# Graph attention on eight cores: the float16 probabilities are copied from SBUF instead of computed from PSUM, and the adjacency masks are staged in two slots instead of one

## The chip, the cores and the metric

The program runs on one Trainium2 chip, on all 8 of its cores. The time is that of the slowest core, in microseconds (us) on the device. Every core computes its own share and no core waits for another in the part that is changed.

## What is computed

The input is `x` (4096 x 128) and a 0/1 matrix `adj` (4096 x 4096). Four blocks follow each other, each with a layer norm ahead and a residual sum behind. The third block, the one that the change touches, is a masked attention over the graph with 2 heads of 64:

```
q = (x @ Wq).reshape(N, HEADS, DH)
k = (x @ Wk).reshape(N, HEADS, DH)
v = (x @ Wv).reshape(N, HEADS, DV)
scores = jnp.einsum('nhd,mhd->hnm', q * SCALE, k)
scores = jnp.where(adj[None, :, :] > 0, scores, NEG_INF)
attn = jax.nn.softmax(scores, axis=-1)
sat = jnp.einsum('hnm,mhd->nhd', attn, v).reshape(N, V_DIM)
out = jnp.concatenate([sat[:SIZE_U] @ weightr, sat[SIZE_U:] @ weightd], axis=0)
return jax.nn.leaky_relu(out + bias, negative_slope=0.01)
```

## The kernel before

The program runs its blocks one after the other: a first graph attention (GAT), a mixture of experts (MoE), the graph attention of the change (`stage_graph_attention`), a self attention and a feed-forward part. Nothing of one block overlaps with the next, apart from loads and the masks of the first chunk of queries, which are made during the MoE.

The graph attention works on 8 chunks of 512 queries. For each chunk and each of the 2 heads it goes over 32 tiles of 128 keys, so a chunk has 64 **units** and the stage has 512. The unit numbered n does the following.

- TensorE makes the scores of 128 keys x 512 queries in one of the two PSUM banks of `ga_pt` (bank n % 2): one matmul at L1344, one at L1346 and four small ones at L1349 that add the mask, turned, from `ga_nm`.
- ScalarE takes the exponential twice from that bank: in float32 to `ga_probs` (4 slots, L1253), and again in float16 to `ga_probs_hi` (7 slots, L1256). The semaphore `probs` counts the first, `highs` the second.
- GpSimd (L1095) or, for every third unit after the first chunk, VectorE (L1174) subtracts the two and gives the float16 rest, `ga_probs_lo`.
- TensorE multiplies the values with the high part (L1359, three units later). The "tails" (L1372, L1374, L1375) multiply with the rest; they are issued in batches of three or four units.

Since there are two banks, the scores of unit n may be written only when unit n-2 has been read. The lines ahead of L1344 in `scores` say so: TensorE waits for `probs` and for `highs` to count n-1.

Beside this runs the preparation of the next chunk: for 16 pieces of 128 queries x 1024 keys, SyncE loads a piece of `adj` (int32, 512 KB) into the staging tile `ga_adj`, VectorE turns it into a mask in bf16 (`to_mask`, L608), TensorE computes the scores of the piece for both heads into the two banks of `ga_pm` (L1300, L1301), and VectorE takes their masked maximum (L1114, to `ga_junk` and `ga_mx`). The maximum is subtracted in the scores through extra rows of `qB` and `kB`. The masks have two tiles, `NM[0]` and `NM[1]`, which the chunks use in turn.

In the graph attention `ga_adj` has one slot: SyncE may load piece n when piece n-1 has been converted (the wait in `read_adj`). During the MoE, when the masks of chunk 0 are made, there are four slots.

Queries that have no neighbour at all ("lone") get the mean of all values: VectorE writes a row `lone` (L1132) and TensorE adds `sumV` times that row (L1400).

The order of all engines' work comes from one list, `schedule()`, in which each step has a place in units: the scores of unit u at u, its values at u + 3.4, the subtraction at u + 1.3. A batch of tails stands about every 3.6 units (`step`), and with it the scores for two maxima; in the last chunk, which prepares nothing, a batch stands every 4 units. In chunk 0 the places are others, since head 1 of its own maxima is still to be done: from unit 31 on, pieces of chunk 1 follow each other at 2.55 units (`31.2 + 2.55 * (q - 4)`).

Of the kernel before, what the change touches and what calls it, by code (L numbers as in the profile page):

```python
# [26 lines left out]
CW = CT * P  # L27
# [542 lines left out]
class Graph:  # L570
# [2 lines left out]
    QW = N // 4  # L573
    QN = 4 * CT
    AS = 4

    def __init__(self, k, ctx):
        self.A = k.sb(ctx, "ga_adj", [P, self.QW], I32)
        self.NM0 = k.sb(ctx, "ga_nm0", [P, CT, N], BF16)
        self.adj_in = [k.sem(f"ga_adj_in{s}") for s in range(self.AS)]  # L580
        self.converted = k.sem("ga_converted")

    def stage_first(self, k, ctx):

        A2 = k.sb(ctx, "ga_adj2", [P, self.AS - 1, self.QW], I32)
        self.staged = [self.A[:]] + [A2[:, i] for i in range(self.AS - 1)]

    def read_adj(self, sp, adj, n):

        c, q = divmod(n, self.QN)  # L590
        t, w = q // 4, q % 4
        slot = n % self.AS if n < self.QN else 0
        if n >= self.QN:
            sp.wait_ge(self.converted, n)
        elif n >= self.AS:
            sp.wait_ge(self.converted, n + 1 - self.AS)
        tile = self.staged[slot] if n < self.QN else self.A[:]
        sp.dma_start(tile, adj[(c * CT + t) * P:(c * CT + t + 1) * P, w * self.QW:(w + 1) * self.QW]).then_inc(self.adj_in[slot], 16)

    def to_mask(self, dve, n, masks):  # L600

        q = n % self.QN
        t, w = q // 4, q % 4
        slot = n % self.AS if n < self.QN else 0
        uses = n // self.AS + 1 if n < self.QN else self.QN // self.AS + n - self.QN + 1
        tile = self.staged[slot] if n < self.QN else self.A[:]
        dve.wait_ge(self.adj_in[slot], 16 * uses)
        dve.tensor_scalar(masks[:, t, w * self.QW:(w + 1) * self.QW], tile, 0.0, -BIG, ALU.is_le, ALU.mult).then_inc(self.converted, 1)  # L608

# [321 lines left out]
def stage_graph_attention(k, gm, a):  # L931
# [9 lines left out]
    TAIL = 3.3  # L941
    U = H * NT
    KB = DH + 2
    BR = 96 + 1
    POOL_EVERY = 3
    PP = 4
    FILLED = 8
    with ExitStack() as ctx:
        qA = k.sb(ctx, "ga_qA", [P, H, N], F16)
        kA = k.sb(ctx, "ga_kA", [P, H, N], F16)  # L950
        qB = k.sb(ctx, "ga_qB", [KB, H, N], F16)
        kB = k.sb(ctx, "ga_kB", [KB, H, N], F16)
        V = k.sb(ctx, "ga_V", [P, NT, H, 2 * DH + 1], F16)
        sumV = k.sb(ctx, "ga_sumV", [1, H, DH + 1], F32)
        We = k.sb(ctx, "ga_We", [BR, 2, H, D + 1], F32)
        We2 = k.sb(ctx, "ga_We2", [P, 2, H, D + 1], F32)
        bias = k.sb(ctx, "ga_bias", [P, D], F32)
# [1 line left out]
        Pr = k.sb(ctx, "ga_probs", [P, PSL, CW], F32)  # L959
        Ph = k.sb(ctx, "ga_probs_hi", [P, HSL, CW], F16)  # L960
# [4 lines left out]
        ms = k.sb(ctx, "ga_ms", [P, H, CT, 2], F16)  # L965
        uA = k.sb(ctx, "ga_uA", [P, CW], F32)
        uB = k.sb(ctx, "ga_uB", [BR, CW], F32)
        lone = k.sb(ctx, "ga_lone", [1, 2, CW], F32)
        rd = k.sb(ctx, "ga_rd", [P, CT], F32)
        Z = k.sb(ctx, "ga_Z", [P, 2, CT, D], F32)  # L970

# [5 lines left out]
        sums = spare[0:1, 2 * H * P + D:2 * H * P + D + H * (2 * DH + 1)].rearrange("p (h o) -> p h o", h=H)  # L977
        ones_row = uA[0:2].bitcast(F16)[:, 0:CW]
        one16 = V[:, 0, 0, 2 * DH:2 * DH + 1]

# [3 lines left out]
        vsum, vsum_ok = k.sem("ga_vsum"), k.sem("ga_vsum_ok")  # L984
# [19 lines left out]
        with ExitStack() as ps_ctx:  # L1004
            pm = k.ps(ps_ctx, "ga_pm", [P, 2, QW])
            pt = k.ps(ps_ctx, "ga_pt", [P, 2, CW])
# [67 lines left out]
            with nc.Block() as block:  # L1074
# [23 lines left out]
                def _(dve):  # L1098
# [77 lines left out]
                    def low_item(n):  # L1176

                        bank = banks[n % PP]
                        if n < len(units):
                            h, s, c = units[n]  # L1180
                            cols = slice(c * CW, (c + 1) * CW)
                            dve.wait_ge(his, 2 * (n + 1))
                            if s == 0:
                                dve.scalar_tensor_tensor(out=qB[0:DH, h, cols], in0=bank[0:DH], scalar=DH ** -0.5,
                                                         in1=qA[0:DH, h, cols], op0=ALU.mult, op1=ALU.subtract).then_inc(los, 1)
                            else:
                                dve.tensor_tensor(kA[0:DH, h, cols], bank[0:DH], kB[0:DH, h, cols], ALU.subtract).then_inc(los, 1)
                        elif n < ITEMS:
                            c = n - len(units)
                            tiles = slice(c * CT, (c + 1) * CT)  # L1190
                            dve.wait_ge(vhigh, c + 1)
                            dve.tensor_tensor(V[:, tiles, :, 0:DH], bank.rearrange("p (t h d) -> p t h d", t=CT, h=H),
                                              V[:, tiles, :, DH:2 * DH], ALU.subtract).then_inc(vmoved, 1)
                        else:
                            dve.wait_ge(vmoved, NC)
                            dve.memset(poB[0:BR], 0.0).then_inc(moved_b, 1)
                            dve.wait_ge(vsum, 1)
                            dve.tensor_copy(sums, bank[0:1, 0:H * (2 * DH + 1)].rearrange("p (h o) -> p h o", h=H)).then_inc(vsum_ok, 1)
                            dve.wait_ge(vsum_ok, 1)
                            dve.tensor_copy(sumV[:], sums[:, :, DH:2 * DH + 1]).then_inc(vsum_ok, 1)  # L1200
# [24 lines left out]
                @block.scalar  # L1225
                def _(act):
                    def item(n):

                        bank = banks[n % PP]
                        if n < len(units):  # L1230
                            h, s, c = units[n]
                            cols = slice(c * CW, (c + 1) * CW)
                            act.wait_ge(projected, n + 1)
                            if s == 0:
                                nc.scalar.activation(qA[:, h, cols], bank, ACT.Copy, scale=DH ** -0.5).then_inc(his, 2)
                            else:
                                nc.scalar.activation(kA[DH:P, h, cols], bank[DH:P], ACT.Copy).then_inc(his, 1)
                                nc.scalar.activation(kB[0:DH, h, cols], bank[0:DH], ACT.Copy).then_inc(his, 1)
                        elif n < ITEMS:
                            c = n - len(units)  # L1240
                            act.wait_ge(vals, c + 1)
                            nc.scalar.activation(V[:, c * CT:(c + 1) * CT, :, DH:2 * DH], bank.rearrange("p (t h d) -> p t h d", t=CT, h=H),
                                                 ACT.Copy).then_inc(vhigh, 1)

                    for what, c, i in plan:
                        if what == "item":
                            item(i)
                        elif what == "scores":
# [12 lines left out]
                @block.tensor
                def _(pe):
# [881 lines left out]
```

## Time and profile before

| what | us |
|---|---|
| median of 3 runs (1892.28 to 1896.3) | 1892.85 |
| the profiled execution, its own time | 1888.14 |
| span of its slowest core (core 2), first to last instruction | 1886.0 |
| TensorE busy in the span | 1635.6 (87%) |
| VectorE busy | 1478.0 (78%) |
| ScalarE busy | 1057.5 (56%) |
| GpSimd busy | 1044.4 (55%) |

All rows below are of core 2, the slowest of this execution, and their times are counted from the start of its span. The graph attention's units run from 651.9 us to about 1433 us. Busy TensorE time holds a modelled end of each matmul, so that matmuls which follow each other every 0.22 us have 0.38 us each in the rows and overlap.

### The profile page before, as it was taken

The page shows a single profiled execution, that of the slowest core. Times are in us where ns is not written, and L with a number is a line of the kernel's source. Part 1 is how long each engine was busy: PE and PEld are TensorE (multiplying, and loading weights), DVE is VectorE, ACT ScalarE, POOL GpSimd, SP SyncE. Part 2 cuts the span into 40 slices and gives each one's busy share as a digit, 9 for nine tenths or more (in the row PEclk, how much of TensorE's full clock was granted, in tenths as well). Part 3 has the DMA queues.
Part 4 walks back from the last instruction along what each step waited for, and adds up shares of the span by engine and source line. Part 5 has one row for each costly group of instructions (what it writes and reads, how often), then busy time and mean ns, then how long its engine had stood idle before and what let it go on. Part 6 is the DMA issues. An engine that isn't in the chain of part 4 may idle for free. (4 is left out here: it accounts for less than half of the span.)

```text
span 1886.0 us, 36644 instructions; the slowest of 8 cores (1875.4 to 1886.0 us)
## 1 busy us (share of the span) xinstructions
PE 1635.6 (87%) x13628; PEld 1030.9 (55%) x13628; DVE 1478.0 (78%) x2772; ACT 1057.5 (56%) x1903; POOL 1044.4 (55%) x877
## 2 busy tenths in 40 slices
PE   3688889887997898899999999999997789999982
PEld 3588888887544443444444444444444356666661
DVE  4599999997677876888787888788624688888865
ACT  0154444454585565676766767677785545444441
POOL 0288888885441175555555555555553356666660
PEclk9999988999898999999999999999998889999995
DMA  6656666621131013232323232323000400000000
GB/s 197 207 168 180 179 179 179 176 61 28 63 105 36 12 54 105 80 101 79 91 79 101 71 102 76 102 79 101 24 1 29 110 1 1 1 1 1 1 1 10
DMA packets 49958, 149.66 MB, mean 79 GB/s; under 512 B 10197, under 2 KB 14357, under 8 KB 49654
## 3 DMA queue, kind: packets, MB, share of 16 engines
q1 hardware_dynamic: 49206, 145.75, 26.1%
q8 instruction: 109, 1.79, 0.4%
q0 software_dynamic: 576, 1.57, 0.3%
q14 instruction: 67, 0.55, 0.1%
HBM read 141.86 MB, written 0.26 MB: 75 GB/s over the span
## 5 line engine op out<-in xcount | busy, mean ns | idle before, releaser
L1095 POOL TENSOR_TENSOR ga_probs_lo<-ga_probs,ga_probs_hi 128x512 f16<-128x512 f32 x363 | 439.5, 1225 | 393.7 <-ACT ga_probs_hi L1256 392.6
L1253 ACT ACTIVATE ga_probs<-ga_pt 128x512 f32<-128x512 f32 x512 | 306.7, 599 | 227.5 <-PE ga_pt L1349 224.7
L370 POOL TENSOR_TENSOR gat_logits<-gat_logits,gat_nm 128x512 f32<-128x512 f32 x240 | 313.0, 1338 | 102.7 <-DVE gat_logits L409 102.7
L1114 DVE CUSTOM_DVE_ANT_0 ga_junk<-ga_pm,ga_nm 128x1024 bf16<-128x1024 f32 x256 | 311.5, 1217 | 39.2 <-PE ga_pm L1301 34.0
L512 PE MATMUL gat_po<-gat_V,gat_probs 128*128 128x129 f32 x2048 | 287.3, 293 | 36.7 <-ACT gat_probs L469 36.7
L1256 ACT ACTIVATE ga_probs_hi<-ga_pt 128x512 f16<-128x512 f32 x512 | 306.3, 598 | 0.9 <-PE ga_poB L1375 0.9
L1651 POOL TENSOR_TENSOR sa_probs_lo<-sa_probs 128x1024 f16<-128x1024 f32 (+2 forms) x192 | 216.8, 1142 | 126.0 <-ACT sa_probs L1777 125.5
L512 PEld LDWEIGHTS gat_po<-gat_V,gat_probs 128*128 128x128 f32 x2048 | 257.5, 202 | 48.6 <-ACT gat_probs L469 44.8
L469 ACT ACTIVATE gat_probs<-gat_logits,gat_f2s 128x512 f32<-128x512 f32 x256 | 181.0, 721 | 182.0 <-POOL gat_logits L370 131.0
L1777 ACT ACTIVATE sa_probs<-sa_pt 128x1024 f32<-128x1024 f32 (+15 forms) x256 | 159.6, 624 | 178.5 <-PE sa_pt L1722 177.0
L1349 PEld LDWEIGHTS ga_pt<-identb,ga_nm 128*128 128x128 bf16 x2048 | 158.4, 97 | 123.1 <-issue 1.1
L1344 PE MATMUL ga_pt<-ga_qA,ga_kA 128*128 128x512 f16 x512 | 195.2, 381 | 15.5 <-ACT ga_probs_hi L1256 14.2
L1349 PE MATMUL ga_pt<-identb,ga_nm 128*128 128x128 bf16 x2048 | 198.4, 218 | 0.0
L1359 PE MATMUL ga_poA<-ga_probs_hi,ga_V 128*128 128x512 f16 x512 | 195.2, 382 | 0.7 <-ACT ga_probs_hi L1256 0.5
L1346 PE MATMUL ga_pt<-ga_qB,ga_kB 66*128 66x512 f16 x512 | 195.5, 382 | 0.0
L409 DVE SCALAR_TENSOR_TENSOR gat_logits<-gat_pr,gat_f2s,gat_rows 128x512 f32<-128x512 f32 x256 | 178.8, 738 | 3.2 <-ACT gat_rows L461 2.0
L1174 DVE TENSOR_TENSOR ga_probs_lo<-ga_probs,ga_probs_hi 128x512 f16<-128x512 f32 x149 | 122.1, 820 | 67.4 <-ACT ga_probs_hi L1256 66.2
L608 DVE TENSOR_SCALAR ga_nm<-ga_adj 128x1024 bf16<-128x1024 int32 x128 | 117.7, 925 | 59.8 <-DMA ga_adj<-in_adj 47.6
L566 DVE TENSOR_SCALAR gat_nm<-gat_adj 128x1024 bf16<-128x1024 int32 x128 | 147.4, 1154 | 20.8 <-DMA gat_adj<-in_adjT 20.8
L1372 PE MATMUL ga_poB<-ga_probs_lo,ga_V 128*32 128x512 f16 x1024 | 138.1, 382 | 5.7 <-DVE ga_probs_lo L1174 4.4
L1794 DVE TENSOR_REDUCE sa_mx<-sa_pm 128x1 f32<-128x512 f32 x192 | 127.5, 687 | 10.8 <-PE sa_pm L1705 7.6
L1705 PE MATMUL sa_pm<-sa_KS,sa_QS 96*128 96x512 f16 x320 | 126.2, 397 | 10.7 <-PEq L1491 7.5
(347 smaller groups left out, 2936.5 us busy)
## 6 DMA issues: line engine op xcount, KB each, us to landing
gat_adj<-in_adjT SPq DMA_DIRECT2D x128, 512.0 KB, 3.7
ga_adj<-in_adj SPq DMA_DIRECT2D x128, 512.0 KB, 3.8
in2T<-in_inlayer2T SPq DMA_DIRECT2D x1, 2048.0 KB, 11.0
sa_KS<-sa_khi SPq DMA_DIRECT2D x16, 128.0 KB
sa_QS<-sa_qhi POOLq DMA_DIRECT2D x8, 128.0 KB, 3.9
sa_KS<-sa_klo SPq DMA_DIRECT2D x8, 128.0 KB
sa_causA<-in_causal_rows SPq DMA_DIRECT2D x1, 512.0 KB
sa_QS<-sa_qlo POOLq DMA_DIRECT2D x4, 128.0 KB, 4.2
```

The lines of the kernel that those rows point to most:

```text
L370: pool.tensor_tensor(L[:, u % LS], L[:, u % LS], NM[:, c % 2, j], ALU.add).then_inc(masked_pool, 1)
L469: nc.scalar.activation(Pr[:, u % PSL], L[:, u % LS], ACT.Exp, bias=g.f2s[:, 0, j:j + 1]).then_inc(probs, 1)
L512: mm = nc.tensor.matmul(po[:, c % 2, t, 0:D + 1], Pr[:, u % PSL, t * P:(t + 1) * P], g.V[:, j, :], start=(j == 0 and t % 2 == 0), stop=Fal ...
L1095: pool.tensor_tensor(Pl[:, n % HSL], Pr[:, n % PSL], Ph[:, n % HSL], ALU.subtract).then_inc(lows_pool, 1)
L1114: dve.tensor_tensor_reduce(junk[:], pm[:, i % 2], NM[c % 2][:, q // 4, keys], 1.0, -2 * BIG, ALU.add, ALU.max, mx[:, c % 2, h, q // 4, q % ...
L1253: nc.scalar.activation(Pr[:, n % PSL], pt[:, n % 2], ACT.Exp).then_inc(probs, 1)
L1256: nc.scalar.activation(Ph[:, n % HSL], pt[:, n % 2], ACT.Exp).then_inc(highs, 1)
L1344: nc.tensor.matmul(pt[:, n % 2], kA[:, h, j * P:(j + 1) * P], qA[:, h, queries], start=True, stop=False, skip_group_check=True)
L1346: nc.tensor.matmul(pt[:, n % 2], kB[:, h, j * P:(j + 1) * P], qB[:, h, queries], start=False, stop=False, skip_group_check=True)
L1349: mm = nc.tensor.matmul(pt[:, n % 2, t * P:(t + 1) * P], NM[c % 2][:, t, j * P:(j + 1) * P], k.identb[:], start=False, stop=(t == CT - 1), ...
L1359: nc.tensor.matmul(poA[:], V[:, j, h, 0:2 * DH], Ph[:, n % HSL], start=(j == 0), stop=(j == NT - 1), skip_group_check=True)
L1651: eng.tensor_tensor(Pl[:, u % PSL, :, o:OWN], Pr[:, u % PSL, :, o:OWN], high(u, o), ALU.subtract).then_inc(done, 1)
```

## The change

It has two parts, and a third that makes room for the second.

- ScalarE's second instruction of a unit no longer takes the exponential of the PSUM bank. It copies `ga_probs` (float32, SBUF) to `ga_probs_hi` (float16), after a wait for its own first instruction. TensorE no longer waits for `highs` before it writes a bank.
- `ga_adj` has two slots in the graph attention (`KEPT = 2`), used in turn, and SyncE may load piece n when piece n-2 has been converted. In the MoE there are still four slots.
- For the 4 KB of the second slot, the rows `lone`, `sumV` and `sums` lose their own tiles. They lie on partition 96 of `qB`, `kB` and the spare tile, which are made 97 partitions high.

No instruction is added, removed or moved on any engine. Cut to its core:

```diff
     AS = 4
+    KEPT = 2
-        self.A = k.sb(ctx, "ga_adj", [P, self.QW], I32)
+        self.A = k.sb(ctx, "ga_adj", [P, self.KEPT, self.QW], I32)
...
-        slot = n % self.AS if n < self.QN else 0
+        slot = n % self.AS if n < self.QN else n % self.KEPT
         if n >= self.QN:
-            sp.wait_ge(self.converted, n)
+            sp.wait_ge(self.converted, n + 1 - self.KEPT)
...
-        uses = n // self.AS + 1 if n < self.QN else self.QN // self.AS + n - self.QN + 1
+        uses = n // self.AS + 1 if n < self.QN else self.QN // self.AS + (n - self.QN) // self.KEPT + 1
...
-        qB = k.sb(ctx, "ga_qB", [KB, H, N], F16)
-        kB = k.sb(ctx, "ga_kB", [KB, H, N], F16)
+        qB = k.sb(ctx, "ga_qB", [ROW + 1, H, N], F16)
+        kB = k.sb(ctx, "ga_kB", [ROW + 1, H, N], F16)
-        sumV = k.sb(ctx, "ga_sumV", [1, H, DH + 1], F32)
-        lone = k.sb(ctx, "ga_lone", [1, 2, CW], F32)
+        lone = qB[ROW:ROW + 1, 0].bitcast(F32)[:, 0:2 * CW].rearrange("p (i n) -> p i n", i=2)
+        sumV = kB[ROW:ROW + 1, 0].bitcast(F32)[:, 0:H * (DH + 1)].rearrange("p (h o) -> p h o", h=H)
...
                             if n >= HSL:
                                 act.wait_ge(used, n + 1 - HSL)
-                            nc.scalar.activation(Ph[:, n % HSL], pt[:, n % 2], ACT.Exp).then_inc(highs, 1)
+                            act.wait_ge(probs, n + 1)
+                            nc.scalar.activation(Ph[:, n % HSL], Pr[:, n % PSL], ACT.Copy).then_inc(highs, 1)
...
                         if n >= 2:
                             pe.wait_ge(probs, n - 1)
-                            pe.wait_ge(highs, n - 1)
```

## Rows read from the trace of the kernel before

**Rows 1.** Engines by stretch: chunk 0, chunks 1 to 6, chunk 7.

```profile
core 2: us, PE busy (x) PEld busy (x) DVE busy (x) ACT busy (x) POOL busy (x), PEclk, DMA share, GB/s
652.00:765.00 113.00, 97.58 (x817) 45.17 (x818) 84.72 (x136) 67.00 (x128) 74.33 (x63) 0.98 0.26 75
765.00:862.00 97.00, 92.38 (x813) 43.67 (x812) 77.70 (x125) 67.61 (x130) 54.66 (x44) 1.00 0.30 88
...
1251.00:1347.00 96.00, 93.14 (x821) 44.28 (x819) 78.33 (x127) 67.87 (x131) 51.63 (x44) 1.00 0.28 84
1347.00:1431.50 84.50, 82.03 (x729) 41.61 (x728) 22.88 (x35) 67.19 (x130) 48.66 (x43) 1.00 0.00 1
```

**Rows 2.** Instructions in order of time, one batch of four units in chunk 7.

```profile
1381.45 0.38 PE L1344 MATMUL ga_pt<-ga_qA,ga_kA 128*128 128x512 f16 x1
...
1382.31 0.60 ACT L1253 ACTIVATE ga_probs<-ga_pt 128x512 f32<-128x512 f32 x1 [0.87 <-PE ga_pt L1349]
1382.32 0.38 PE L1344 MATMUL ga_pt<-ga_qA,ga_kA 128*128 128x512 f16 x1
...
1382.80 0.59 ACT L1256 ACTIVATE ga_probs_hi<-ga_pt 128x512 f16<-128x512 f32 x1
...
1383.28 0.60 ACT L1253 ACTIVATE ga_probs<-ga_pt 128x512 f32<-128x512 f32 x1
...
1383.54 0.38 PE L1344 MATMUL ga_pt<-ga_qA,ga_kA 128*128 128x512 f16 x1 [0.18 <-ACT ga_probs_hi L1256]
...
1383.76 0.62 ACT L1256 ACTIVATE ga_probs_hi<-ga_pt 128x512 f16<-128x512 f32 x1
...
1384.52 0.38 PE L1344 MATMUL ga_pt<-ga_qA,ga_kA 128*128 128x512 f16 x1
...
1386.47 0.38 PE L1344 MATMUL ga_pt<-ga_qA,ga_kA 128*128 128x512 f16 x1
```

**Rows 3.** Waits of 652 to 1435 us: in total, times, longest.

```profile
DVE ga_nm L608 <- DMA ga_adj<-in_adj: 47.6, 43, 2.4
...
PE ga_pm L1300 <- DVE ga_mx L1114: 16.4, 18, 1.8
...
PE ga_pt L1344 <- ACT ga_probs_hi L1256: 14.2, 81, 0.2
```

**Rows 4.** ScalarE's groups: busy, mean ns | idle before.

```profile
L1253 ACT ACTIVATE ga_probs<-ga_pt 128x512 f32<-128x512 f32 x512 | 306.7, 599 | 227.5 <-PE ga_pt L1349 224.7
L1256 ACT ACTIVATE ga_probs_hi<-ga_pt 128x512 f16<-128x512 f32 x512 | 306.3, 598 | 0.9 <-PE ga_poB L1375 0.9
...
L1586 ACT ACTIVATE sa_Vb<-sa_rest 128x512 bf16<-128x512 f32 x8 | 5.1, 643 | 1.7 <-DVE sa_Vh L1612 1.7
...
L1581 ACT ACTIVATE sa_Vb<-sa_pv 128x512 bf16<-128x512 f32 x8 | 4.8, 600 | 0.3 <-PE sa_pv L1555 0.3
...
L1253 ACT ACT_TABLE_LOAD x1 | 1.3, 1283 | 0.0
```

**Rows 5.** In order of time: small steps at the program's end.

```profile
1880.04 0.17 DVE L649 TENSOR_REDUCE ff_sm<-ff_lg 128x4 f32<-128x16 f32 x1
1880.24 0.17 DVE L650 TENSOR_TENSOR ff_lg<-ff_lg,ff_sm 128x16 f32<-128x16 f32 x1
1880.45 0.21 ACT L1989 ACTIVATE ff_lg<-ff_lg 128x16 f32<-128x16 f32 x1 [1.28 <-DVE ff_lg L650]
```

**Rows 6.** VectorE in order of time, late in chunk 0.

```profile
744.26 1.43 DVE L608 TENSOR_SCALAR ga_nm<-ga_adj 128x1024 bf16<-128x1024 int32 x1 [1.74 <-DMA ga_adj<-in_adj]
745.62 1.21 DVE L1114 CUSTOM_DVE_ANT_0 ga_junk<-ga_pm,ga_nm 128x1024 bf16<-128x1024 f32 x1
746.76 0.08 DVE L1114 DVE_READ_ACCUMULATOR2_ANT ga_mx<- 128x1 f32 x1
747.01 1.23 DVE L1114 CUSTOM_DVE_ANT_0 ga_junk<-ga_pm,ga_nm 128x1024 bf16<-128x1024 f32 x1 [0.17 <-DVE ga_mx L1114]
748.16 0.08 DVE L1114 DVE_READ_ACCUMULATOR2_ANT ga_mx<- 128x1 f32 x1
750.11 0.69 DVE L608 TENSOR_SCALAR ga_nm<-ga_adj 128x1024 bf16<-128x1024 int32 x1 [1.86 <-DMA ga_adj<-in_adj]
```

**Rows 7.** Waits of 706 to 756 us, the second half of chunk 0.

```profile
DVE ga_nm L608 <- DMA ga_adj<-in_adj: 11.9, 9, 2.1
...
PE ga_pm L1300 <- DVE ga_mx L1114: 6.9, 6, 1.8
```

**Rows 8.** Waits of 765 to 1251 us, chunks 1 to 5.

```profile
DVE ga_nm L608 <- DMA ga_adj<-in_adj: 31.0, 30, 2.4
...
PEld ga_poB L1372 <- DVE ga_probs_lo L1174: 7.3, 7, 1.8
...
PE ga_pm L1300 <- DVE ga_mx L1114: 6.1, 8, 1.5
```

**Rows 9.** DMA issues: KB each, median us to landing.

```profile
ga_adj<-in_adj SPq DMA_DIRECT2D x128, 512.0 KB, 3.8
```

More of the change, by code:

```diff
@@ L583, in stage_first @@
     def stage_first(self, k, ctx):
-        A2 = k.sb(ctx, "ga_adj2", [P, self.AS - 1, self.QW], I32)
-        self.staged = [self.A[:]] + [A2[:, i] for i in range(self.AS - 1)]
+        A2 = k.sb(ctx, "ga_adj2", [P, self.AS - self.KEPT, self.QW], I32)
+        self.staged = [self.A[:, i] for i in range(self.KEPT)] + [A2[:, i] for i in range(self.AS - self.KEPT)]
     def read_adj(self, sp, adj, n):
@@ L591, in read_adj @@
         t, w = q // 4, q % 4
-        slot = n % self.AS if n < self.QN else 0
+        slot = n % self.AS if n < self.QN else n % self.KEPT
         if n >= self.QN:
-            sp.wait_ge(self.converted, n)
+            sp.wait_ge(self.converted, n + 1 - self.KEPT)
         elif n >= self.AS:
             sp.wait_ge(self.converted, n + 1 - self.AS)
-        tile = self.staged[slot] if n < self.QN else self.A[:]
+        tile = self.staged[slot] if n < self.QN else self.A[:, slot]
         sp.dma_start(tile, adj[(c * CT + t) * P:(c * CT + t + 1) * P, w * self.QW:(w + 1) * self.QW]).then_inc(self.adj_in[slot], 16)
@@ L603, in to_mask @@
         t, w = q // 4, q % 4
-        slot = n % self.AS if n < self.QN else 0
-        uses = n // self.AS + 1 if n < self.QN else self.QN // self.AS + n - self.QN + 1
-        tile = self.staged[slot] if n < self.QN else self.A[:]
+        slot = n % self.AS if n < self.QN else n % self.KEPT
+        uses = n // self.AS + 1 if n < self.QN else self.QN // self.AS + (n - self.QN) // self.KEPT + 1
+        tile = self.staged[slot] if n < self.QN else self.A[:, slot]
         dve.wait_ge(self.adj_in[slot], 16 * uses)
@@ L943, in stage_graph_attention @@
     KB = DH + 2
-    BR = 96 + 1
+    ROW = 96
+    BR = ROW + 1
     POOL_EVERY = 3
@@ L976, in stage_graph_attention @@
         Wv = spare[:, 2 * H * P:2 * H * P + D]
-        sums = spare[0:1, 2 * H * P + D:2 * H * P + D + H * (2 * DH + 1)].rearrange("p (h o) -> p h o", h=H)
+        lone = qB[ROW:ROW + 1, 0].bitcast(F32)[:, 0:2 * CW].rearrange("p (i n) -> p i n", i=2)
+        sumV = kB[ROW:ROW + 1, 0].bitcast(F32)[:, 0:H * (DH + 1)].rearrange("p (h o) -> p h o", h=H)
+        sums = spare[ROW:ROW + 1, 2 * H * P + D:2 * H * P + D + H * (2 * DH + 1)].rearrange("p (h o) -> p h o", h=H)
         ones_row = uA[0:2].bitcast(F16)[:, 0:CW]
@@ L1199, in low_item @@
                             dve.wait_ge(vsum_ok, 1)
-                            dve.tensor_copy(sumV[:], sums[:, :, DH:2 * DH + 1]).then_inc(vsum_ok, 1)
+                            dve.tensor_copy(sumV, sums[:, :, DH:2 * DH + 1]).then_inc(vsum_ok, 1)
                             dve.wait_ge(vsum_ok, 2)
@@ L1345, in scores @@
                                          start=True, stop=False, skip_group_check=True)
-                        nc.tensor.matmul(pt[:, n % 2], kB[:, h, j * P:(j + 1) * P], qB[:, h, queries],
+                        nc.tensor.matmul(pt[:, n % 2], kB[0:KB, h, j * P:(j + 1) * P], qB[0:KB, h, queries],
                                          start=False, stop=False, skip_group_check=True)
```

## The prediction, made before the changed kernel ran

> **What bounds the kernel now.** I read the table of engines by stretch first. The blocks follow each other, so what the graph attention saves is saved at the end. It takes 779.5 us: 113 us for chunk 0, 96 to 97 us for the chunks behind it (two of the six stand in the rows), 84.5 us for chunk 7 [rows 1]. TensorE is busy for 92 to 93 of 96 to 97 us at full granted clock, but its busy time holds modelled ends, so this does not yet say that it never stands still. VectorE has 78 of these 97 us, ScalarE 68, GpSimd 52 to 55. In chunk 0 TensorE has only 97.6 of 113 us.
>
> The instructions in order of time show where TensorE stands still [rows 2]. The scores of four units start at 1381.45, 1382.32, 1383.54 and 1384.52, the next batch at 1386.47: a period of 5.02 us. The first step is 0.87 us, which is a unit (scores and values) without a wait. The second is 1.22, so 0.35 us is a stall, and the third 0.98, a stall of 0.11. The reason stands beside it: unit 1's second exponential ran from 1382.80 to 1383.39, and the scores that reuse its bank start 0.15 us later. Without the two stalls the period would be 4.56 us.
>
> The list of waits counts this kind: 81 waits of TensorE's L1344 for `ga_probs_hi`, 14.2 us [rows 3]. That is 0.18 each, but a matmul that is followed at once needs 0.22 us and has 0.38 in the row, so the true stall is 0.18 + 0.38 - 0.22, about the 0.35 read above. 81 times 0.35 is 28 us. The stall of 0.11 behind most of them shows as no idle at all; 70 of them, a guess from the pattern, are 8 us. So about 36 us of the stage is TensorE waiting for the second exponential.
>
> The second kind is VectorE's wait for the load of a mask piece, 47.6 us in 43 waits [rows 3]. It is VectorE's own time, and counts only where VectorE is late for TensorE. That is so in chunk 0, where TensorE waits 6.9 us for a maximum in the 50 us in which VectorE waits 11.9 us for loads [rows 7]. In chunks 1 to 5 it is 31.0 us of waiting for loads against 6.1 us of TensorE waiting for maxima, and 7.3 us of its weight loads waiting for VectorE's rests [rows 8].
>
> **Part one, the copy.** The bank is now free after the first exponential. In the batch above that ended at 1382.91 instead of 1383.39, so unit 2's scores could start at 1383.06; they are ready at 1381.45 + 2 x 0.87 = 1383.19. The stall of 0.35 is gone.
>
> The price is on ScalarE. Now its two instructions start 0.49 and 0.48 us apart, though each lasts 0.60: they overlap by 0.11 [rows 2]. A unit thus costs 0.97 us. In the new kernel the copy must wait for the exponential's end: 0.60, plus the delay of an engine's wait for itself, plus the copy. The trace has no such wait on ScalarE. VectorE's step behind its own result starts 0.03 us after that one's end, and ScalarE's behind VectorE's 0.04 us [rows 5]; the largest own wait that I find is 0.17 us, VectorE's L1114 behind its accumulator read [rows 6]. I take 0.04, nearest in kind (ScalarE, SBUF), and keep 0.03 and 0.17 as bounds. The copy from SBUF: an ACTIVATE of 128x512 float32 from SBUF to 16 bits has 643 ns, and its sister from PSUM 600 [rows 4], so 0.64, of which 0.11 overlaps with the next exponential. The sum is 0.60 + 0.04 + 0.53 = 1.17 us a unit (1.16 to 1.30).
>
> The Trainium skill speaks against this part: "VectorE: DVE Perf Modes", section on the trn2 errata, gives ScalarE 224 + N cycles from SBUF and 172 + N from PSUM at 1.2 GHz, 43 ns more for this instruction, which by its figures adds 22 us to ScalarE over 512 units. The two rows above differ by the same 43 ns, so the trace agrees; what decides is whether ScalarE is waited for at all.
>
> It is, a little. With TensorE free of the bank, the exponentials of a batch start at 0.86 (the row's 1382.31 less 1381.45), then 1.17 apart: 0.86, 2.03, 3.20. The fourth unit's scores would be ready at 3 x 0.87 = 2.61 and need the second exponential, which ends at 2.63, plus 0.15: 2.78. A stall of 0.17 stays in a batch of four, none in a batch of three. So the old stalls of 36 us go, and about 60 batches of four (of 81 and more) give back 0.17 each, 10 us. **Net gain of part one: 26 us.** With 1.30 instead of 1.17 the fourth waits until 0.86 + 1.30 + 0.60 + 0.15 = 2.91, a stall of 0.30, and 18 us are given back. In chunk 7 four units of ScalarE would be 5.20 us against the period of 5.02 now, so its 16 batches would lose 3 us, where the stalls alone (0.46 less 0.30) would have left a gain of 3: another 5 to 6. Low end of this term 36 - 18 - 5 = 13; high end 30, if ScalarE's share stays hidden.
>
> The values (three units later) and the rests start up to 0.2 us later behind a later `highs`. Both have a lag of more than two units of 1.4 us; at nothing. Without that cover each batch of tails would wait 0.2 us, 130 batches, 26 us.
>
> Copy and Exp alternate now. A table load of 1.28 us would be ruinous, but L1253 has one in the whole stage, though the copies of L1259 already come between its exponentials [rows 4]; at nothing.
>
> **Part two, the slots.** A load is 3.8 us from issue to landing [rows 9], and with one slot it is issued only when the piece before has been converted. Late in chunk 0 pieces follow at 744.26 and 750.11 [rows 6]. In that turn VectorE works 1.43 for the conversion and two times 1.3 for the maxima with their gaps, about 4.0 us of 5.85, and then waits 1.86. With two slots the load of the next piece is under way one whole turn earlier; 3.8 us lies within any turn of 4 us, and the waits vanish. In the 50 us window that is 11.9 us [rows 7]. TensorE has enough room there: chunk 0 takes 16 us more than a later chunk [rows 1]. Then GpSimd is next (74.3 of 113 us, and in chunk 0 every rest is its own), and TensorE itself. I take 10 of the 11.9; bounds 0 and 12.
>
> In chunks 1 to 6 the masks' waits free VectorE by 6 us a chunk, which TensorE sees only through 6.1 us of waits for maxima and the like for rests [rows 8], for five chunks. I take 5 us for six; bounds 0 and 12. **Part two: 15 us.**
>
> **Part three, partition 96.** The same copies, the same one-row matmul, on another partition; 16 matmul groups in all. At nothing.
>
> **Sum.** 26 + 10 + 5 = 41 us. The profiled execution's own 1888.14 becomes 1847; the median of the runs shown is 4.7 above it, and 1892.85 - 41 is **1852 us**. What a measurement can tell from no change here is about 0.2%, 3.8 us.
>
> **Rivals.**
> - *ScalarE's wait for itself is dear* (0.17 and not 0.04). It speaks for it that no row has this wait; against, that both SBUF rows say 0.03 to 0.04. Part one gives 13, part two 15: 1865.
> - *The masks' waits are hidden anyway*: VectorE is late for another reason, as its 78 us of a 92 us chunk, or GpSimd's rests in chunk 0, hold the pace. Its waits for TensorE's work (L1114, L1174) speak against it. Part one alone, 26: 1867.
> - *VectorE becomes the bound in all chunks*: at 92 us a chunk it is 85% busy in a fixed order. If a chunk can't fall under 94.5, 2 us of six chunks are lost: 1864.
> - *ScalarE becomes the bound everywhere, slower than before.* It decides when its unit exceeds the mean of 1.52 us that a unit takes now (779.5 / 512), which needs an own wait of 0.39 us. At 0.45 the stage has 512 x 1.58 = 809 us, 29 more: 1922. Only a pipeline refill that no row shows would do it.
> - *No change*: the stalls at the bank come back one step later, at the values or tails, since TensorE's order is fixed. Then 1889 to 1893. The lag of three units speaks against it.
>
> **How the numbers follow.** The forecast has 0.62, the dear wait 0.10, the hidden masks 0.12, VectorE as the bound 0.09, no change 0.04, slower 0.03. Range: the gain's terms at their high ends give 30 + 12 + 12, 54 us, 1839; I go to 1836. On the other side the rivals at 1864 to 1867 are in, with a few us for two of them together: 1872. Outside lie no change, slower, and the far tails. Faster by over 0.2% 0.93, within it 0.04, slower 0.03.
>
> **What would show it.** Right: no wait of L1344 for L1256, fewer and shorter ones for L1253; L1256 at about 640 ns and 0.64 us behind its exponential's start; no wait of L608 for the DMA in the second half of chunk 0, which shrinks from 113 to about 100 us; a middle chunk of 92 to 93 us; chunk 7 about 80 us. Wrong: ScalarE's pair more than 1.25 us apart within a batch, or middle chunks that stay at 95 while L1300 waits longer for VectorE.

## The result and the profile after

| | us |
|---|---|
| the changed kernel, median of 4 runs (1870.51 to 1876.58) | 1874.13 |
| before, median of 4 runs | 1892.57 |
| ratio, 95% interval | 0.9888 (0.9847 to 0.9929) |
| the profiled execution after, its own time; span of its slowest core (core 5) | 1872.08; 1869.9 |

The kernel is 1.1% faster: 21 us by the ratio, where 41 were forecast. Measured once more on another chip it had 0.9892 (0.9864 to 0.9919), the same.

These are the engines by stretch of the changed kernel, cut at its own chunks: 0, 1, 3, 4 and 7. They answer to [rows 1].

```profile
core 5: us, PE busy (x) PEld busy (x) DVE busy (x) ACT busy (x) POOL busy (x), PEclk, DMA share, GB/s
652.50:759.00 106.50, 97.47 (x815) 44.66 (x816) 82.62 (x136) 74.33 (x127) 75.86 (x63) 0.97 0.26 80
759.00:857.50 98.50, 94.22 (x821) 45.12 (x818) 78.71 (x126) 75.06 (x131) 54.13 (x44) 0.97 0.28 87
...
953.50:1046.00 92.50, 91.31 (x819) 44.41 (x817) 79.45 (x128) 74.94 (x131) 53.66 (x44) 1.00 0.30 92
1046.00:1144.00 98.00, 94.00 (x818) 45.00 (x817) 80.17 (x127) 75.10 (x131) 53.33 (x43) 0.97 0.28 87
...
1332.00:1416.00 84.00, 81.72 (x737) 42.26 (x733) 22.72 (x36) 74.62 (x132) 50.25 (x43) 1.00 0.01 1
```

As the mean of the eight cores chunk 0 lost 6 us and chunk 7 3 us (110.9 to 105.3 and 86.0 to 82.8, in the table of the experiments). Of the middle chunks only one kind, 3 and 6, went to the forecast 92 us; chunks 1 and 4 have 98, and there the granted clock is 0.97. It had been 1.00.

ScalarE's groups in the graph attention, and below them the waits, answer to [rows 4] and [rows 3].

```profile
L1259 ACT ACTIVATE ga_probs_hi<-ga_probs 128x512 f16<-128x512 f32 x512 | 323.4, 632 | 47.8 <-ACT ga_probs L1255 1.5 <-PE ga_poB L1377 0.3
L1255 ACT ACTIVATE ga_probs<-ga_pt 128x512 f32<-128x512 f32 x512 | 300.2, 586 | 112.1 <-PE ga_pt L1351 110.5 <-POOL ga_probs_lo L1097 0.3
```

```profile
PEld ga_pt L1346 <- ACT ga_probs L1255: 31.4, 94, 0.8
...
PEld ga_pm L1303 <- DVE ga_mx L1116: 25.9, 33, 3.1
...
PE ga_pm L1303 <- DVE ga_mx L1116: 16.3, 17, 2.8
```

The 81 waits of TensorE for the float16 copy are gone, and no wait of VectorE for a load is left anywhere. The copy stands idle 47.8 us ahead of itself, 0.09 for each of 512: that is ScalarE's wait for its own exponential. But TensorE's waits for a maximum, of which the second slot was to remove a part, are as long as before (16.3 us, 16.4 in [rows 3]), and the longest grew from 1.8 to 2.8 us.

One batch of four units in chunk 7, in order of time, answers to [rows 2].

```profile
1391.42 0.58 ACT L1255 ACTIVATE ga_probs<-ga_pt 128x512 f32<-128x512 f32 x1
...
1391.61 0.38 PE L1346 MATMUL ga_pt<-ga_qA,ga_kA 128*128 128x512 f16 x1
...
1392.10 0.63 ACT L1259 ACTIVATE ga_probs_hi<-ga_probs 128x512 f16<-128x512 f32 x1
...
1392.48 0.38 PE L1346 MATMUL ga_pt<-ga_qA,ga_kA 128*128 128x512 f16 x1
...
1392.63 0.58 ACT L1255 ACTIVATE ga_probs<-ga_pt 128x512 f32<-128x512 f32 x1
...
1393.36 0.38 PE L1346 MATMUL ga_pt<-ga_qA,ga_kA 128*128 128x512 f16 x1
1393.84 0.58 ACT L1255 ACTIVATE ga_probs<-ga_pt 128x512 f32<-128x512 f32 x1
...
1394.47 0.39 PE L1346 MATMUL ga_pt<-ga_qA,ga_kA 128*128 128x512 f16 x1
...
1395.05 0.58 ACT L1255 ACTIVATE ga_probs<-ga_pt 128x512 f32<-128x512 f32 x1
...
1396.26 0.58 ACT L1255 ACTIVATE ga_probs<-ga_pt 128x512 f32<-128x512 f32 x1
...
1396.44 0.38 PE L1346 MATMUL ga_pt<-ga_qA,ga_kA 128*128 128x512 f16 x1
```

The scores now step by 0.87, 0.88 and 1.11 us: the stall of the third unit is gone and the fourth has 0.24, near the forecast 0.17. The period is 4.83 us. ScalarE's exponentials start at 1391.42, 1392.63, 1393.84, 1395.05 and 1396.26, every 1.21 us without a pause, and four of these are 4.84. Of the 63 steps from one exponential to the next in chunk 7, 55 are of this length: there ScalarE is the bound.

The place that the forecast missed is early in chunks 1 and 4. VectorE in chunk 4, in order of time (the dots leave out its accumulator reads):

```profile
1058.99 0.68 DVE L1156 TENSOR_TENSOR ga_Z<-ga_Z 128x512 f32<-128x512 f32 x1
1059.60 1.22 DVE L1116 CUSTOM_DVE_ANT_0 ga_junk<-ga_pm,ga_nm 128x1024 bf16<-128x1024 f32 x1
...
1060.74 1.63 DVE L609 TENSOR_SCALAR ga_nm<-ga_adj 128x1024 bf16<-128x1024 int32 x1
1062.29 1.21 DVE L1116 CUSTOM_DVE_ANT_0 ga_junk<-ga_pm,ga_nm 128x1024 bf16<-128x1024 f32 x1
...
1063.43 0.68 DVE L1158 SCALAR_TENSOR_TENSOR ga_Z<-ga_Z 128x512 f32<-128x512 f32 x1
1064.03 1.65 DVE L1176 TENSOR_TENSOR ga_probs_lo<-ga_probs,ga_probs_hi 128x512 f16<-128x512 f32 x1
1065.60 1.64 DVE L1161 TENSOR_TENSOR X<-X,ga_Z 128x512 f32<-128x512 f32 x1
1067.17 1.21 DVE L1116 CUSTOM_DVE_ANT_0 ga_junk<-ga_pm,ga_nm 128x1024 bf16<-128x1024 f32 x1
...
1068.31 0.86 DVE L96 BATCH_NORM_STATS2 ln_bn<-X 128x6 f32<-128x128 f32 x4
1069.10 1.15 DVE L1176 TENSOR_TENSOR ga_probs_lo<-ga_probs,ga_probs_hi 128x512 f16<-128x512 f32 x1
1070.17 1.64 DVE L609 TENSOR_SCALAR ga_nm<-ga_adj 128x1024 bf16<-128x1024 int32 x1
1071.73 1.21 DVE L1116 CUSTOM_DVE_ANT_0 ga_junk<-ga_pm,ga_nm 128x1024 bf16<-128x1024 f32 x1
```

and TensorE at the same time:

```profile
1069.77 0.39 PE L1303 MATMUL ga_pm<-ga_kB,ga_qA 64*128 64x512 f16 x1
...
1073.01 0.60 PE L1303 MATMUL ga_pm<-ga_kB,ga_qA 64*128 64x512 f16 x1 [2.85 <-DVE ga_mx L1116]
```

From 1059.0 to 1072.9, 14 us, VectorE doesn't pause once. On top of masks, maxima and rests it has the end of the chunk before: three steps on its output (L1156, L1158, L1161) and the statistics of four tiles (L96). TensorE wants the next maximum's bank at 1069.98 and has it at 1073.01. Its matmul there lasts 0.60 us instead of 0.38: the clock has fallen. The engines around this place, after,

```profile
1055.00:1069.00 14.00, 13.55 (x124) 7.43 (x121) 13.22 (x21) 9.88 (x17) 7.35 (x6) 1.00 0.24 76
1069.00:1073.00 4.00, 1.16 (x9) 0.52 (x8) 3.95 (x5) 2.87 (x5) 3.04 (x3) 0.90 0.01 1
1073.00:1083.00 10.00, 9.99 (x70) 4.27 (x71) 6.65 (x11) 4.22 (x8) 2.64 (x3) 0.70 0.37 106
```

and on the same core before:

```profile
1069.00:1073.00 4.00, 2.85 (x30) 1.15 (x27) 4.00 (x6) 1.27 (x3) 1.65 (x2) 1.00 0.26 95
1073.00:1083.00 10.00, 8.58 (x78) 3.71 (x75) 8.93 (x16) 6.95 (x14) 5.96 (x5) 1.00 0.30 92
```

TensorE did almost nothing for 3 us (1.16 us busy of 4), and then had the clock at 0.70 on average, that is partly at the lower of its two levels (1.2 and 2.4 GHz), for 10 us. That costs 3 us more than the stop itself. Before, its two stops at this place were 1.3 us long each and the clock stayed at the upper level.

The length of the stretch without a pause doesn't explain the stop. In chunk 3 of the same core VectorE runs for 19 us without a pause (966.9 to 986.0), and no stop of TensorE there is over 0.9 us. It begins with the same work:

```profile
966.90 0.69 DVE L1156 TENSOR_TENSOR ga_Z<-ga_Z 128x512 f32<-128x512 f32 x1
...
969.25 0.69 DVE L609 TENSOR_SCALAR ga_nm<-ga_adj 128x1024 bf16<-128x1024 int32 x1
...
972.05 0.68 DVE L1176 TENSOR_TENSOR ga_probs_lo<-ga_probs,ga_probs_hi 128x512 f16<-128x512 f32 x1
972.65 0.68 DVE L1161 TENSOR_TENSOR X<-X,ga_Z 128x512 f32<-128x512 f32 x1
...
975.18 0.84 DVE L609 TENSOR_SCALAR ga_nm<-ga_adj 128x1024 bf16<-128x1024 int32 x1
975.95 1.21 DVE L1116 CUSTOM_DVE_ANT_0 ga_junk<-ga_pm,ga_nm 128x1024 bf16<-128x1024 f32 x1
```

From L1156 to the end of the fourth maximum this is 10.3 us, and in chunk 4 it was 13.9, for the same instructions in nearly the same order. What differs is how long single ones take: masks, rests and L1161 have 0.7 to 0.8 us here, and 1.63, 1.65, 1.64, 1.15 and 1.64 there, while GpSimd subtracts beside them:

```profile
1063.90 2.80 POOL L1097 TENSOR_TENSOR ga_probs_lo<-ga_probs,ga_probs_hi 128x512 f16<-128x512 f32 x2 [2.09 <-ACT ga_probs_hi L1259]
```

In the whole stage, on all cores, every one of the 619 masks, rests and L1161 that took over 0.8 us overlapped with a subtraction of GpSimd; not one of the 1137 that overlapped with none took so long. The maxima keep their 1.2 us either way. As the mean of the eight cores this piece of work takes 13.9 us in chunks 1 and 4, 12.4 in 2 and 5 and 10.3 in 3 and 6, in the order of the chunks' own lengths (97, 95 and 92 us). In the kernel before it took 13.2, 12.1 and 11.3.

### The profile page after: what moved, and what is told of

Same layout as the page of the kernel before. It is cut to its first block and busy times, and to the rows that moved or that the text cites. A ratio compares the mean times of both kernels' runs of the same rounds, so it can differ in the third digit from the quotient of the medians.

```text
span 1869.9 us, 36639 instructions; the slowest of 8 cores (1853.2 to 1869.9 us)
## 1 busy us (share of the span) xinstructions
PE 1633.3 (87%) x13628; PEld 1035.2 (55%) x13628; DVE 1467.8 (78%) x2772; ACT 1115.6 (60%) x1903; POOL 1055.5 (56%) x877
## 5 line engine op out<-in xcount | busy, mean ns | idle before, releaser
L1097 POOL TENSOR_TENSOR ga_probs_lo<-ga_probs,ga_probs_hi 128x512 f16<-128x512 f32 x363 | 446.2, 1231 | 370.9 <-ACT ga_probs_hi L1259 364.2
L1255 ACT ACTIVATE ga_probs<-ga_pt 128x512 f32<-128x512 f32 x512 | 300.2, 586 | 112.1 <-PE ga_pt L1351 110.5
L1259 ACT ACTIVATE ga_probs_hi<-ga_probs 128x512 f16<-128x512 f32 x512 | 323.4, 632 | 47.8 <-ACT ga_probs L1255 1.5
L1116 DVE CUSTOM_DVE_ANT_0 ga_junk<-ga_pm,ga_nm 128x1024 bf16<-128x1024 f32 x256 | 311.6, 1217 | 45.8 <-PE ga_pm L1304 41.4
L512 PE MATMUL gat_po<-gat_V,gat_probs 128*128 128x129 f32 x2048 | 283.2, 290 | 33.9 <-ACT gat_probs L469 33.9
L512 PEld LDWEIGHTS gat_po<-gat_V,gat_probs 128*128 128x128 f32 x2048 | 252.8, 198 | 46.9 <-ACT gat_probs L469 42.3
L1176 DVE TENSOR_TENSOR ga_probs_lo<-ga_probs,ga_probs_hi 128x512 f16<-128x512 f32 x149 | 112.5, 756 | 90.2 <-ACT ga_probs_hi L1259 88.1
L566 DVE TENSOR_SCALAR gat_nm<-gat_adj 128x1024 bf16<-128x1024 int32 x128 | 146.5, 1147 | 19.6 <-DMA gat_adj<-in_adjT 19.6
L1376 PE MATMUL ga_poB<-ga_probs_lo,ga_V 128*1 128x512 f16 x512 | 137.4, 382 | 0.0
L1377 PE MATMUL ga_poB<-ga_probs_hi,ga_V 128*1 128x512 f16 x512 | 137.4, 382 | 0.0
```

Source lines behind the costliest of these rows:

```text
L512: mm = nc.tensor.matmul(po[:, c % 2, t, 0:D + 1], Pr[:, u % PSL, t * P:(t + 1) * P], g.V[:, j, :], start=(j == 0 and t % 2 == 0), stop=Fal ...
L1097: pool.tensor_tensor(Pl[:, n % HSL], Pr[:, n % PSL], Ph[:, n % HSL], ALU.subtract).then_inc(lows_pool, 1)
L1116: dve.tensor_tensor_reduce(junk[:], pm[:, i % 2], NM[c % 2][:, q // 4, keys], 1.0, -2 * BIG, ALU.add, ALU.max, mx[:, c % 2, h, q // 4, q % ...
L1259: nc.scalar.activation(Ph[:, n % HSL], Pr[:, n % PSL], ACT.Copy).then_inc(highs, 1)
```

## The experiments

For each kernel I give the ratio of its time to the kernel before on the same chip, and what its profiled execution shows of the graph attention: the length from the first scores matmul to 2 us after the last one's start, the mean of 8 cores ("stage" in the tables, with chunk 0, the sum of chunks 1 to 6, and chunk 7). The ratio carries the rest of the program's noise too; where two kernels stand in another order by it than by the stage, their intervals overlap.

**One part at a time, and the price of the copy.** The first has one slot (`KEPT = 1`).

> The copy and the lone rows on partition 96, but one staging slot for the masks in the graph attention, as before. Theory A (the gain comes from the freed bank, and VectorE's fixed work then holds TensorE up): the stalls of TensorE ahead of the scores go as in the changed kernel, chunk 7 falls to about 83 us, and chunk 0 stays at 109 to 112 us since VectorE still waits for loads there. Faster than before by 10 to 16 us. Rival B (the slots bring most of it, the copy little, since ScalarE is slower): within 5 us of before.

The second has two slots and the old ScalarE:

```diff
-                            act.wait_ge(probs, n + 1)
-                            nc.scalar.activation(Ph[:, n % HSL], Pr[:, n % PSL], ACT.Copy).then_inc(highs, 1)
+                            nc.scalar.activation(Ph[:, n % HSL], pt[:, n % 2], ACT.Exp).then_inc(highs, 1)
...
                             pe.wait_ge(probs, n - 1)
+                            pe.wait_ge(highs, n - 1)
```

> Two staging slots and the lone rows on partition 96; ScalarE takes the exponential twice from PSUM and TensorE waits for both, as before. Theory A: chunk 0 falls by about 6 us to 105 or so, the middle chunks by at most 0.5 us each, chunk 7 stays at 86 us; 6 to 9 us faster than before. Rival B: 12 us or more, with middle chunks 1 us shorter each, since VectorE is no longer late.

The third is the changed kernel with `pe.wait_ge(highs, n - 1)` alone put back.

> The changed kernel, with the one wait put back: TensorE waits for the float16 copy too before it writes a bank of scores. What is left of the change on ScalarE is then its price alone: 0.23 us more for each unit on the way from a bank's scores to its release. Theory A: the stall of 0.35 us in each batch becomes 0.57 and the one behind it 0.34, so the stage loses 12 to 20 us against two slots alone, and the kernel is slower than before by 5 to 12 us. Rival C (ScalarE's extra time is hidden, and the release a little later costs nothing): the same time as two slots alone.

The fourth, run later, splits that price: it keeps the bank's wait and ScalarE's wait for itself, but reads PSUM.

```diff
                             act.wait_ge(probs, n + 1)
-                            nc.scalar.activation(Ph[:, n % HSL], Pr[:, n % PSL], ACT.Copy).then_inc(highs, 1)
+                            nc.scalar.activation(Ph[:, n % HSL], pt[:, n % 2], ACT.Exp).then_inc(highs, 1)
...
                             pe.wait_ge(probs, n - 1)
+                            pe.wait_ge(highs, n - 1)
```

> Two slots; ScalarE takes the exponential twice from PSUM, with a wait for its own first one between them, and TensorE waits for both. Against two slots alone (a graph attention of 766.3 us) this has ScalarE's own wait and nothing else; against the run with the copy and the bank's wait kept (802.9 us) it lacks the read from SBUF. Theory A: the second exponential starts 0.69 us after the first instead of 0.49, so the wait costs 0.20 us of each release and the SBUF read 0.03 to 0.04; the stage is at 792 to 799 us. Rival F (the read from SBUF is the dear part): under 785 us.

| kernel | ratio (95%) | chunk 0 | 1 to 6 | 7 | stage |
|---|---|---|---|---|---|
| before | 1 | 110.9 | 581.5 | 86.0 | 778.5 |
| both (the change) | 0.9888 (0.9847 to 0.9929) | 105.3 | 568.6 | 82.8 | 756.6 |
| copy alone | 0.9953 (0.9937 to 0.9968) | 110.5 | 572.6 | 82.8 | 765.9 |
| slots alone | 0.9949 (0.9925 to 0.9973) | 105.5 | 574.6 | 86.0 | 766.2 |
| bank's wait kept | 1.0125 (1.0110 to 1.0141) | 107.0 | 603.3 | 92.5 | 802.8 |
| ScalarE's own wait, PSUM read | 1.0082 (1.0054 to 1.0111) | 105.9 | 600.4 | 91.6 | 798.0 |

Each part brings 12 us of the stage by itself (9 and 10 us by the ratio), and both 22. Theory A had the copy's share about right (10 to 16, of which the ratio shows 9), and the slots' share too low in the middle chunks: with the old ScalarE they gave 7 us there, not 3. Rival B has that number, but falls on the copy, which brings as much as the slots.

Without the freed bank the copy costs 37 us against slots alone, nearly twice the upper end of the 12 to 20 expected. The timeline of that kernel in chunk 7 shows the two stalls of a batch just as they were expected: scores start at 1393.76, 1394.64, 1396.08 and 1397.29, so the second step is 1.44 us where it was 1.22 (a stall of 0.57), and the third 1.21 (0.34). It was the sum that fell short. Both stalls together are 0.45 us more a batch, 36 us for 81 batches; the first alone is 0.22, 18 us, and only that one was counted. 32 of the 37 us come with the wait of ScalarE for itself (798.0 against 766.2), 5 with the read from SBUF (Copy in place of Exp changes nothing: a Copy of 128x512 from PSUM, L1262, has 598 ns, the Exp 597); theory A's 792 to 799 held, and rival F fell. So the change is two things that only work together: the copy from SBUF is slower, and the bank that it sets free is what pays.

**VectorE's dense place.** The three output steps and the statistics are moved apart, in all chunks but the last:

```diff
-                    at += [(t0 + U + LAG + 2 + 2 * i, "add_output", c, i) for i in (1, 2, 3)]
-                    at += [(t0 + U + LAG + 9, "stats", c, 0)]
+                    late_by = (0, 2, 10, 18) if c < NC - 1 else (0, 0, 0, 0)
+                    at += [(t0 + U + LAG + 2 + 2 * i + late_by[i], "add_output", c, i) for i in (1, 2, 3)]
+                    at += [(t0 + U + LAG + 9 + (24 if c < NC - 1 else 0), "stats", c, 0)]
```

> The changed kernel, with VectorE's work at the end of each chunk but the last (three steps on the output, and the statistics of 4 tiles) spread over the first half of the next chunk instead of standing 2 to 4 units apart. Nothing is added or left out. Theory A (VectorE runs without a pause for 13 us early in a chunk, TensorE stands still for 3 us for a maximum, and the granted clock falls behind such stops): TensorE's waits for maxima fall from 14 us to under 8 in chunks 1 to 6, falls of the clock inside the stage become rare, 5 to 10 us faster than the changed kernel. Rival D (VectorE is short over the whole chunk, not at one place, or GpSimd's contention sets it): the waits move to other places, within 2 us of the changed kernel.

The changed kernel was run again beside the next three:

> The changed kernel once more, on the chip of the next three, so that they are compared with it on one chip. Its first measurement had 0.9888 of the time before; theory A and its rivals expect 0.985 to 0.993, with a graph attention of 751 to 762 us on each core.

`POOL_EVERY = 4` instead of 3:

> The changed kernel, but VectorE makes the float16 rest of every fourth unit instead of every third; GpSimd makes the others. VectorE loses 5 subtractions of 0.76 us in each of 7 chunks, 4 us a chunk, and GpSimd gains 5 of 1.23 us, to about 60 of 93 us. Theory A (TensorE waits for VectorE early in a chunk, where VectorE's fixed work is dense): the waits for maxima fall by a third, 3 to 8 us faster than the changed kernel. Rival D (GpSimd's contention and lateness set it): the waits of the tails for rests grow by as much, same or slower.

both edits together:

> VectorE's work at a chunk's end spread out as in the run before last batch's, and every fourth rest on VectorE. Theory A: the two relieve the same stop, so together they give little over the spreading alone: a graph attention of 738 to 744 us against 744.5. Rival D: slower than the spreading alone by 3 us or more, GpSimd's rests being late for the tails.

and the spreading with the old ScalarE (two slots):

> Two slots and VectorE's work spread out, but the exponential twice from PSUM and TensorE waiting for both. Theory A (VectorE's dense place only holds TensorE up once the bank's stalls are gone): 3 to 5 us less than the 766.3 us that the stage has with two slots alone, since 4.4 us of waits for maxima are all that is there. Rival E (the spreading helps by itself): 10 us less or more, and then the copy's own share is smaller than taken.

Last, `POOL_EVERY = 4` with one slot, and with the old ScalarE:

> The copy, every fourth rest on VectorE, but one staging slot. Theory A (the second slot pays where VectorE is late, and VectorE is no longer late in the middle chunks): the middle chunks stay at 90.6 to 91.5 us, chunk 0 is 4 to 7 us longer than the 105.3 with two slots, so 5 to 10 us slower than with two slots. Rival G (a load comes too late for a chunk of 90.6 us whatever VectorE does, since a turn is then 5.1 us and a conversion, its issue and its landing take nearly that): 92 us or more in each middle chunk, 14 us or more slower.

> Two slots, every fourth rest on VectorE, the exponential twice from PSUM and TensorE waiting for both. Theory A: with VectorE out of the way, what the copy brings is seen alone. Middle chunks of 94.5 us, chunk 7 of 86.0, a graph attention of about 759 us, so that the copy is worth 27 us against the 732 us with it, as the count of stalls said. Rival E: the copy is worth under 20 us there too, so a middle chunk is under 93.5 us here.

| kernel | ratio (95%) | chunk 0 | 1 to 6 | 7 | stage |
|---|---|---|---|---|---|
| the change, again | 0.9892 (0.9864 to 0.9919) | 106.0 | 570.5 | 82.8 | 759.3 |
| + spread | 0.9834 (0.9821 to 0.9847) | 105.5 | 556.2 | 82.8 | 744.5 |
| + every fourth rest | 0.9749 (0.9716 to 0.9781) | 106.0 | 543.7 | 82.8 | 732.5 |
| + both | 0.9754 (0.9722 to 0.9786) | 104.9 | 543.6 | 82.8 | 731.3 |
| two slots, old ScalarE, spread | 0.9864 (0.9832 to 0.9896) | 105.3 | 567.4 | 86.0 | 758.9 |
| one slot, copy, every fourth | 0.9883 (0.9835 to 0.9930) | 110.0 | 563.6 | 82.8 | 756.4 |
| two slots, old ScalarE, every fourth | 0.9911 (0.9873 to 0.9950) | 105.6 | 579.0 | 86.0 | 770.5 |

Spreading gave 12 to 15 us of stage, more than the 5 to 10 expected. It took chunks 1 and 4 from 97 to 92 us and left 2 and 5 at 94, where TensorE stops 2.1 us for a rest late in the chunk. Taking five rests a chunk from VectorE gave 24 to 27 us, where 3 to 8 were expected. With every fourth rest a middle chunk is 90.6 us, six times over, and TensorE has no stop left ahead of a maximum there. What rival D forecast for this run, tails late for GpSimd's five more rests, did not come. But the other thing it names, that GpSimd's work beside VectorE's sets it, does not fall: the piece of work that took 13.9, 12.4 and 10.3 us takes 9.8 in all six chunks, with one rest fewer in it and without an output step, a rest or a mask over 0.7 us (core 4, chunk 4). So this run changed both how much VectorE has to do and what runs beside it, and no run parts the two. Both edits together are no better than the fewer rests alone (731.3, 732.5) and 13 us better than the spreading alone, so of the two only the rests were needed; I had expected the reverse. The spreading with the old ScalarE gave 7 us (766.2 to 758.9), between theory A's 3 to 5 and rival E's 10: VectorE's dense place cost a little already when the bank's stalls covered it, and twice as much without them. Three chunks of the changed kernel with every fourth rest, the stretches cut to whole microseconds:

```profile
758.00:849.00 91.00, 90.97 (x816) 44.25 (x814) 73.51 (x121) 74.33 (x130) 58.15 (x48) 0.99 0.31 94
849.00:939.00 90.00, 89.97 (x812) 43.91 (x814) 73.93 (x121) 74.33 (x130) 59.17 (x48) 1.00 0.31 95
939.00:1030.00 91.00, 90.97 (x828) 44.16 (x820) 74.97 (x123) 75.12 (x132) 60.04 (x49) 1.00 0.31 94
```

Two expectations failed in an instructive way. Every fourth rest with the **old** ScalarE is no gain but a loss of 4 us of stage against slots alone (770.5, 766.2; each kernel's cores lie within 2 us, while the ratios can't tell the two apart): where a rest falls in VectorE's order matters, not only how many there are. The trace shows one way in which it does. VectorE's rests in the middle chunks take 0.92 us on average, against 0.81 with slots alone and 0.74 with the copy and every fourth rest, for they overlap more often with GpSimd's. A chunk has 64 units, so that with every third the places shift from chunk to chunk and come back after three; chunks 1 and 4, 2 and 5, 3 and 6 of the change are pairs of equal length. With every fourth all chunks are alike: 90.6 us each with the copy, 96.5 each without. The waits of TensorE for rests in chunks 1 to 5 of the kernel with the old ScalarE are longer (core 0) than in the run with slots alone (2.3 us there, core 6):

```profile
PE ga_poB L1374 <- DVE ga_probs_lo L1176: 5.7, 5, 1.1
```

And one slot with the copy and every fourth rest stays at 93.2 to 94.8 us a chunk where two slots have 90.6: 24 us in all, rival G. VectorE waits for loads again:

```profile
DVE ga_nm L609 <- DMA ga_adj<-in_adj: 36.9, 43, 2.0
...
PEld ga_pm L1303 <- DVE ga_mx L1116: 16.5, 28, 1.4
...
PE ga_pm L1303 <- DVE ga_mx L1116: 7.8, 11, 1.1
```

On cores 0, 2 and 5 there are 43, 41 and 32 such waits in this stretch, where the kernel before had 25, 30 [rows 8] and 22, though VectorE has less to do. A shorter chunk makes a single slot late more often; the second slot was worth 12 us before the copy, 9 beside it, and 24 when VectorE was relieved too.

## Why the prediction was right or wrong

The sign was right and the size was twice too large: 41 us forecast, 21 measured by the ratio. 1874.13 lies 2 us above the range's end of 1872; 1892.85 times the ratio of 0.9888 is 1871.7, at its edge.

To compare term by term I take the starts of all TensorE instructions of the stage and add up what lies between two of them beyond the 0.21 us of a full matmul (0.05 of a small one), by the instruction that was late, the mean of 8 cores.

| term | forecast | before | after | measured |
|---|---|---|---|---|
| stops ahead of scores (part one), all chunks | -26 | 37.1 | 7.9 | -29.2 |
| stops ahead of maxima, chunk 0 (part two) | -10 | 12.1 | 6.1 | -6.0 |
| stops ahead of maxima and tails, chunks 1 to 6 | -5 | 14.4 | 19.6 | +5.2 |
| time lost at the lower clock, whole stage | none | 1.2 | 6.0 | +4.8 |
| the rest of the stage's stops, small each | none | | | +3 |
| **stage** | **-41** | 778.5 | 756.6 | **-22** |
| behind the stage, to the program's end | none | 454.4 | 457.4 | +3 |

- **The bank's stalls, right.** 36 us were read from the trace, 37.1 are there by the starts, and 7.9 of the 10 given back are left. The same term with VectorE out of the way is the difference between the kernels with the copy and without it that have no stops ahead of maxima in the middle chunks: 758.9 less 731.3, 27.6 us, against 26 forecast (they differ too in which rests VectorE makes).
- **ScalarE's wait for itself, mis-sized.** 0.09 us and not 0.04, a unit of 1.21 us and not 1.17. It was inside the bounds. It costs most in chunk 7, where ScalarE is the bound: 3.2 us gained of the 5 forecast. The copy's length was right (632 ns in the row, 0.64 forecast). The float16 instruction that reads PSUM behind the same own wait has 597 ns, so the source in SBUF costs 35 ns. An estimate from the cycles in the Trainium skill's page "VectorE: DVE Perf Modes", section on the trn2 errata, is 43 ns; the trace agrees in kind.
- **The slots in chunk 0, too high.** 5.6 us and not 10. All of VectorE's waits for loads went, but not all of that was TensorE's.
- **The slots in the middle chunks: the step that failed.** "I take 5 us for six" came from the waits as they stood with the old pace. Alone, the slots gave even more, 7 us. Beside the copy TensorE's stops for VectorE grew: in chunks 1 and 4 the work between L1156 and the fourth maximum takes 13.9 us, 0.7 more than before, and TensorE now wants it 5% sooner. The rival "VectorE becomes the bound in all chunks" had this half right: chunks 3 and 6 reached 92.3 and 92.1 us, as forecast, and the others hang at one or two places each. The forecast judged VectorE by its share of a chunk (85%), and not by when each maximum and rest is due, nor by what GpSimd does to its lengths.
- **The clock, not thought of.** On the slowest core the clock fell four times in chunks 1 to 5, each time within or right behind a stop of TensorE of 2.1 or 3.0 us; the kernel before had no fall in these chunks on any core, and its longest stop in them was 1.9 us. Not every such stop had a fall: on the eight cores 13 of 16 stops of 3.0 us had one, and 6 of 15 of 2.1 to 2.4 us. With slots alone there was no fall either. With the spreading 1.5 us of loss are left of 4.5 in chunks 1 to 6, and with every fourth rest 0.1.
- **Behind the stage** 3 us are lost that no term had. The kernels with the copy have 455.4 to 457.4 us there (462.7 in the run with the copy alone, where four cores had a granted clock of 0.84 to 0.87 behind the stage instead of 0.90 to 0.91), those with the old ScalarE 453.7 to 454.4. I did not try why, and it stays open. (The stage also began 2 us later in the profile after, as it did in kernels of either kind.)

So the stage missed 19 of its 41 us, and what took them is shown: they went to TensorE's stops for VectorE and to the clock that fell behind those. Making every fourth rest on VectorE removes both in the middle chunks and returns 24 to 27 us. How much of that is the work it takes off VectorE, and how much the subtractions of GpSimd that no longer stand beside VectorE's, is not shown.

## What to carry to other kernels

A stop that one engine causes can cover another engine's. Before summing the gains of two parts, ask for each engine that comes next what it has to do before each result is due, and lay that beside the new pace; its share of the stage says little, and so does the length of a run without a pause (14 us of it in chunk 4 went with a stop of 3 us, 19 us of it in chunk 3 with none). Take the lengths of its instructions from that place: the same ones took 10.3 us in one chunk and 13.9 in another. And when a stage gets faster, look at a one-slot load again: the same round trip that was hidden in the old turn is late in the new one.

A unit's cost on an engine with a second instruction that needs the first's result is the full length of the first, plus the wait for itself; the overlap that back-to-back instructions had is gone with it.

## What the runs showed of the hardware

- ScalarE behind its own result starts 0.09 us after that one's end, and 0.68 to 0.69 us after its start; without the wait it started 0.49 after it. For 512 pairs on the path that cost 32 us. In the kernel that has this wait and reads PSUM:

```profile
1393.32 0.60 ACT L1259 ACTIVATE ga_probs_hi<-ga_pt 128x512 f16<-128x512 f32 x1
1393.82 0.59 ACT L1255 ACTIVATE ga_probs<-ga_pt 128x512 f32<-128x512 f32 x1
1394.50 0.60 ACT L1259 ACTIVATE ga_probs_hi<-ga_pt 128x512 f16<-128x512 f32 x1
```

- The granted clock of a TensorE that is 96% busy over a chunk (94.00 of 98 us) still fell behind a single stop of 2.85 us: 1.00, then 0.70 over the 10 us behind it. That is 3 us of TensorE's time more, as much as the stop itself. Three of the 16 stops of this length in chunks 1 to 6 (3.0 us by the starts) had no fall.
- VectorE's subtraction of 128x512, its mask of 128x1024 and its sum L1161 take 0.68 us alone, and up to 1.67 us beside GpSimd's subtraction; the maximum, L1116, has 1.2 us in both cases.
